# A gated graph network kernel: graph 0's chunks lead both load queues, the weights follow without a wait, and the first slot's rows are centred on GpSimd and turned on TensorE

## The diff under test

It acts on the first slot. The load order of both queues is new; GpSimd centres the rows of groups 0 and 1 (`centre`), into `h0_rows`; the fold of w4 goes from GpSimd to VectorE, and each fold is one instruction in place of four; group 1's first state is turned by TensorE into the r banks, in place of VectorE's transposes and the trip through device memory. On every engine the first slot's instructions are put in another order. The loop is as before, save that `reset` is split in two functions and `r_sums` takes one bank.

```diff
+        SPARE_TURNS = 8
@@ prep_bank
-            return (*z_ps, *r_ps, *agg_ps)[n]
+            return (*z_ps, r_ps[0], *agg_ps, agg_ps[0])[n]
@@ sync
+            sp.dma_start(x_in[0][:, 0], x_groups[0][:, 0, 0]).then_inc(first_x_loaded[0], 16)
+            sp.dma_start(x_in[0][:, NC:RC], x_groups[0][:, 1]).then_inc(first_x_loaded[1], 16)
+            load_mat("u3")
             for s in range(STREAMS):
                 sp.sem_inc(stored[s], 16)
-            for b in range(GB):
-                sp.dma_start(x_in[0][:, NC * b:NC * (b + 1)], x_groups[0][:, b]).then_inc(first_x_loaded[b], 16)
-            load_mat("w4")
-            load_mat("w3")
+            for semaphore, turns in ((h0_blocks_done, KC), (h0_spilled, SPILL), (h0_landed, TURN)):
+                sp.sem_inc(semaphore, turns)
+            for m in ("w4", "w3"):
+                load_mat(m)
             load_x(1, 1)
+            for m in ("w5", "u5"):
+                load_mat(m)
             ...
-            turn_first(1, 1)
             run_slots(slot, sp)
@@ gpsimd
             def fold(m):
                 pool.wait_ge(mat_loaded[m], 16)
-                for c in range(2):
-                    for half in range(2):
-                        ...
-                ins.then_inc(folded_sum, 1)
+                nc.gpsimd.tensor_tensor(rows[m][:, :, 0:D], rows[m][:, :, 0:D], rows[m][:, :, D:2 * D],
+                                        ALU.add).then_inc(folded_sum[m], 1)
+            def centre(n, s, part):
+                pool.wait_ge(first_scale_done, n)
+                for rc in part:
+                    ins = nc.gpsimd.tensor_scalar(h0_rows[s][:, rc], x_in[s][:, rc], inv_std[s][:, rc:rc + 1],
+                                                  shift[s][:, rc:rc + 1], ALU.mult, ALU.add)
+                ins.then_inc(centred_done if n == 1 else h0_done, 1)
             for b in range(GB):
-                first_inv_std(b + 1, 0, range(NC * b, NC * (b + 1)))
-            for m in folded:
-                fold(m)
+                half = range(NC * b, NC * (b + 1))
+                first_inv_std(b + 1, 0, half)
+                centre(b + 1, 0, half)
+            pool.wait_ge(nat_lo_done, GB)
+            fold("w3")
+            fold("w5")
+            sum_biases()
             first_inv_std(GB + 1, 1, range(RC))
-            sum_biases()
+            centre(GB + 1, 1, range(RC))
@@ scalar
+            act.dma_start(x_in[0][:, 1], x_groups[0][:, 0, 1]).then_inc(first_x_loaded[0], 16)
             act.dma_start(rows["adj"][:], ...)
-            act.dma_start(rows["u3"][:], ...)
             ...
-            act.dma_start(rows["w5"][:], ...)
-            act.dma_start(rows["u5"][:], ...)
             ...
                 if j == 1:
-                    act.wait_ge(h0_landed, TURN)
-                    first_state_hi(1)
+                    relu_first_state(1, r_ps)
             ...
             mat_hi(0)
             first_nat_hi(0)
+            first_nat_hi(1)
             mat_hi(1)
-            first_nat_hi(1)
             ...
-            normalise(1)
+            act.wait_ge(h0_done, 2)
+            for b in range(GB):
+                part = slice(NC * b, NC * (b + 1))
+                nc.scalar.activation(nat_hi[1][:, part], h0_rows[1][:, part], ACT.Relu).then_inc(nat_hi_done, 1)
             z_sigmoids(0, 1)
+            relu_state_hi(1, r_ps)
@@ vector
-            for b in range(GB):
-                dve.wait_ge(first_x_loaded[b], 16)
-                first_mean_var(b + 1, 0, halves[b])
+            dve.wait_ge(first_x_loaded[0], 32)
+            first_stats(0, halves[0])
+            first_var_eps(1, 0, halves[0])
+            dve.wait_ge(first_x_loaded[1], 16)
+            first_stats(0, halves[1][:1])
             first_shift(1, 0, halves[0])
+            first_stats(0, halves[1][1:])
+            first_var_eps(2, 0, halves[1])
             mat_lo(0)
-            dve.wait_ge(first_scale_done, 1)
-            centre(0)
+            relu_nat_lo(0, 0)
             first_shift(2, 0, halves[1])
-            first_nat_lo(0)
-            dve.wait_ge(first_scale_done, 2)
-            centre(1)
+            dve.wait_ge(mat_loaded["w4"], 16)
+            nc.vector.tensor_tensor(rows["w4"][:, :, 0:D], rows["w4"][:, :, 0:D], rows["w4"][:, :, D:2 * D],
+                                    ALU.add).then_inc(folded_sum["w4"], 1)
+            relu_nat_lo(0, 1)
             mat_lo(1)
-            first_nat_lo(1)
             ...
-            first_blocks(1, 1)
             ...
-            first_rows_lo(1, 1)
+            for b in range(GB):
+                relu_nat_lo(1, b)
             keep_state(0, lambda c: first_state(0, c))
+            relu_state_lo(1, r_ps)
@@ tensor
             keep_warm(WARM_TURNS)
             turn_mat(0)
-            turn_mat(1)
-            keep_warm(WARM_TURNS)
+            keep_warm(SPARE_TURNS)
+            pe.wait_ge(first_scale_done, 1)
+            keep_warm(SPARE_TURNS // 2)
             pe.wait_ge(mat_hi_set, 1)
             first_aggregate_hi(0)
-            turn_first_rows(0)
+            turn_mat(1)
+            pe.wait_ge(centred_done, 1)
+            turn_first_rows(0, 0, cand_ps)
             first_aggregate_lo(0)
             first_aggregate_hi(1)
-            turn_first_rows(1)
+            pe.wait_ge(h0_done, 1)
+            turn_first_rows(0, 1, cand_ps)
+            turn_mat(2)
             first_aggregate_lo(1)
-            turn_mat(2)
-            turn_mat(3)
             ...
             for o in range(KC):
                 open_cand(0, o)
+            pe.wait_ge(h0_done, 2)
+            for c in range(KC):
+                pe.wait_ge(r_pre_done, c + 1)
+            for b in range(GB):
+                turn_first_rows(1, b, r_ps)
```

More of the change, by code:

```diff
@@ L78, in gated_graph_network @@
         minus_one = sb("minus_one", [P, RC])
-        centred = sb("centred", [P, RC, D])
         x_in = per_stream("x_in", [P, RC, D])
@@ L132, in gated_graph_network @@
         identity_set = sem("identity_set")
-        folded_sum = sem("folded_sum")
+        folded_sum = {m: sem(f"{m}_folded_sum") for m in folded}
         mat_turned = sem("mat_turned")
@@ L370, in _ @@
         def _(act):
+            act.dma_start(x_in[0][:, 1], x_groups[0][:, 0, 1]).then_inc(first_x_loaded[0], 16)
             act.dma_start(rows["adj"][:], adj.rearrange("(c p) k -> p c k", p=P)).then_inc(mat_loaded["adj"], 16)
-            act.dma_start(rows["u3"][:], u3_w.rearrange("(p c) k -> p c k", c=2)).then_inc(mat_loaded["u3"], 16)
             act.wait_ge(blank_set, 1)
             nc.scalar.activation(table_warm[:], table_warm[:], ACT.Sigmoid)
-            act.dma_start(rows["w5"][:], w5_w.rearrange("(p c) k -> p c k", c=2)).then_inc(mat_loaded["w5"], 16)
-            act.dma_start(rows["u5"][:], u5_w.rearrange("(p c) k -> p c k", c=2)).then_inc(mat_loaded["u5"], 16)
             def normalise(s):
@@ L404, in save_agg_hi, with save_shared, reset_gate @@
                     nc.scalar.activation(agg_hi[:, c], agg_ps[c][:], ACT.Copy).then_inc(agg_hi_done, 1)
[L406 to L411, removed]
+            def save_shared(q, c):
+                act.wait_ge(shared_mm, count(q, c))
+                nc.scalar.activation(shared[:, c], z_ps[c][:], ACT.Copy).then_inc(shared_saved, 1)
+            def reset_gate(q):
                 for c in range(KC):
@@ L415, in reset, with save_rh_hi @@
                                          bias=gate_bias[:, 1, c:c + 1]).then_inc(r_done, 1)
+            def save_rh_hi(q):
                 for c in range(KC):
@@ L439, in slot @@
                         nc.scalar.activation(state_hi[back][:, c], h_t[back][:, c], ACT.Copy).then_inc(state_hi_done, 1)
-                save_shared(q)
-                reset(q)
+                for c in range(KC):
+                    save_shared(q, c)
+                reset_gate(q)
+                save_rh_hi(q)
                 act.wait_ge(kept_done, count(q - 1, KC - 1))
@@ L473, in first_nat_hi, with relu_state_hi, relu_first_state @@
                                          ).then_inc(nat_hi_done if c == NC - 1 else first_nat_hi_done, 1)
+            def relu_state_hi(q, banks):
+                for c in range(KC):
+                    act.wait_ge(h0_turned, count(q, c))
+                    nc.scalar.activation(state_hi[q][:, c], banks[c][:], ACT.Relu).then_inc(state_hi_done, 1)
+            def relu_first_state(q, banks):
+                for c in range(KC):
+                    act.wait_ge(state_lo_done, count(q, c))
+                    nc.scalar.activation(first_state(q, c), by_quadrant(banks[c][:]), ACT.Relu).then_inc(h0_t_saved, 1)
             mat_hi(0)
             first_nat_hi(0)
+            first_nat_hi(1)
             mat_hi(1)
-            first_nat_hi(1)
-            for c in range(KC):
-                act.wait_ge(h0_turned, c + 1)
-                nc.scalar.activation(state_hi[0][:, c], cand_ps[c][:], ACT.Relu).then_inc(state_hi_done, 1)
+            relu_state_hi(0, cand_ps)
```

(106 more changed lines are left out.)

## What the kernel has to compute

```python
# x (32, 256, 256): 32 graphs of 256 nodes with 256 features; adj (256, 256)
h = jnp.maximum(_layernorm(x, axis=-1), 0.0)
for _ in range(3):
    a = jnp.einsum('nm,bmd->bnd', adj, h)
    av = jnp.concatenate([a, a], axis=-1)
    z  = sigmoid(av @ w3_w.T + w3_b + h @ u3_w.T + u3_b)
    r  = sigmoid(av @ w4_w.T + w4_b + h @ u3_w.T + u3_b)
    hv = tanh(av @ w5_w.T + w5_b + (r * h) @ u5_w.T + u5_b)
    h  = (1.0 - z) * h + z * hv
out = x + h
```

## The kernel as it stood

| what | value |
|---|---|
| time, median of 3 runs | 828.28 us (828.19 to 828.44) |
| the profiled execution, its own time | 829.69 us |
| its span, first to last instruction | 827.9 us |
| busy: TensorE, VectorE, ScalarE, GpSimd | 99%, 81%, 66%, 5% |
| TensorE's share of the chain that ended last | 95% |
| granted TensorE clock, mean | 0.998 |

### One profiled run, no edit

How to read it: one execution, slowest core, us unless ns; L and a number is a source line. 1 busy time by engine, 2 the same in 40 slices (tenths; PEclk the granted TensorE clock), 3 DMA queues, 4 the chain that set the end, 5 groups by cost and what they waited for, 6 DMA issues and landing times.

```text
span 827.9 us, 12122 instructions
## 1 busy us (share of the span) xinstructions
PE 818.5 (99%) x4120; PEld 685.0 (83%) x4120; DVE 671.4 (81%) x1123; ACT 545.0 (66%) x938; POOL 43.8 (5%) x84
## 2 busy tenths in 40 slices
PE   8999999999999999999999999999999999999997
PEld 6788888888888888888888888888888888888886
DVE  6878888878888887888788887887888788887776
ACT  5767657666675766666776667665776667666664
POOL 4002000010001100011000110001100011000000
PEclk9999999999999999999999999999999999999999
DMA  4252353423442244423434334343343433433213
GB/s 166 75 154 77 102 149 107 125 76 111 149 135 86 77 125 152 127 76 101 136 117 127 101 95 135 115 124 109 106 127 101 129 124 102 127 87 108 86 51 102
DMA packets 71758, 92.75 MB, mean 112 GB/s; under 512 B 6592, under 2 KB 63168, under 8 KB 71744
## 3 DMA queue, kind: packets, MB, share of 16 engines
q1 hardware_dynamic: 70896, 91.12, 36.5%
q10 hardware_dynamic: 848, 1.44, 0.5%
HBM read 51.65 MB, written 40.89 MB: 112 GB/s over the span
## 4 chain that ended last, share of the span: by engine, by line
PE 95%; DVE 2%; ACT 1%; DMA 1%; issue 0%; SPq 0%; DVEq 0%
PE z_ps L743 11%; PE z_ps L737 11%; PE z_ps L739 11%; PE cand_ps L737 10%; PE cand_ps L743 10%; PE cand_ps L739 10%; PE r_ps L737 5%; PE r_ps L743 5%; PE r_ps L739 5%; PE agg_ps L764 5%; PE agg_ps L763 5%; PE agg_ps L767 5%; DMA x_in<-in_x_dram 1%; ACT h_rows L380 0%; ACT z_gate L422 0%
## 5 line engine op out<-in xcount | busy, mean ns | idle before, releaser
L414 ACT ACTIVATE r_gate<-r_gate,gate_bias 128x512 f32<-128x512 f32 x96 | 68.7, 724 | 105.3 <-DVE r_gate L568 105.3
L568 DVE TENSOR_TENSOR r_gate<-r_ps,shared 128x512 f32<-128x512 f32 x96 | 65.1, 685 | 53.8 <-PE r_ps L743 53.8
L404 ACT ACTIVATE agg_hi<-agg_ps 128x512 fp32r<-128x512 f32 x96 | 57.2, 598 | 65.7 <-PE agg_ps L767 65.7
L763 PE MATMUL agg_ps<-adj_hi,nat_hi 128*128 128x256 f32 x376 | 96.4, 280 | 0.0
L764 PE MATMUL agg_ps<-adj_lo,nat_hi 128*128 128x256 f32 x376 | 96.3, 279 | 0.0
L547 DVE TENSOR_TENSOR cand<-z_gate,cand 128x512 f32<-128x512 f32 x94 | 64.6, 688 | 30.1 <-ACT cand L398 30.1
L409 ACT ACTIVATE shared<-z_ps 128x512 f32<-128x512 f32 x96 | 57.1, 594 | 46.5 <-PE z_ps L743 46.5
L398 ACT ACTIVATE cand<-cand_ps,gate_bias 128x512 f32<-128x512 f32 x94 | 63.1, 690 | 34.8 <-PE cand_ps L743 34.8
L578 DVE TENSOR_TENSOR rh_lo<-r_gate,rh_hi 128x1024 fp32r<-128x1024 f32 x48 | 58.8, 1225 | 24.2 <-ACT rh_hi L418 23.7
L739 PE MATMUL z_ps<-state_hi,u_lo 128*128 128x512 f32 x192 | 76.1, 396 | 0.0
L739 PE MATMUL z_ps<-agg_hi,w_lo 128*128 128x512 f32 x192 | 76.0, 396 | 0.0
(11 more groups left out here) (136 smaller groups left out, 1854.5 us busy)
## 6 DMA issues: line engine op xcount, KB each, us to landing
h_scratch<-h_blocks SPq DMA_DIRECT2D x248, 128.0 KB, 2.4
h_rows<-h_scratch SPq DMA_DIRECT2D x47, 512.0 KB, 3.3
x_out<-in_x_dram SPq DMA_DIRECT2D x16, 512.0 KB, 4.5
x_in<-in_x_dram SPq DMA_DIRECT2D x15, 512.0 KB, 5.5
h_t<-h_scratch SPq DMA_DIRECT2D x15, 512.0 KB, 3.3
out_dram<-x_out SPq DMA_DIRECT2D x15, 512.0 KB, 3.0
rows_w<-in_L_gnn_w_w_dram SPq DMA_DIRECT2D x2, 512.0 KB, 8.3
x_in<-in_x_dram SPq DMA_DIRECT2D x2, 256.0 KB, 5.3
```

Source lines behind the costliest of these rows:

```text
L414: nc.scalar.activation(r_gate[:, c], r_gate[:, c], ACT.Sigmoid, bias=gate_bias[:, 1, c:c + 1]).then_inc(r_done, 1)
L568: nc.vector.tensor_tensor(r_gate[:, c], r_ps[c][:], shared[:, c], ALU.add).then_inc(r_pre_done, 1)
L763: pe.matmul(dst, nat_hi[s][:, rc, cols_d], hi["adj"][:, c], start=c == 0, stop=False)
```

## Forecast, written ahead of the run

The prediction took TensorE to bound the loop and rows to bound the start; 2.5 us at the start plus 1.2 us of waits less 1.0 us of transposes made 2.7 us, or 825.5 us, between 823.8 and 828.2 us.

## Measured

The kernel needs nearly the same time, 0.14% less.

| | before | after |
|---|---|---|
| median | 828.33 us (828.19 to 828.52, 20 runs) | 827.29 us (825.85 to 828.87, 20 runs) |
| ratio to before, 95% interval | | 0.9986 (0.9980 to 0.9993) |
| the profiled execution, time and span | 829.69 us, 827.9 us | 826.24 us, 824.4 us |

The median fell by 1.04 us, the fastest run lies 2.48 us under before's median, and the spread grew from 0.33 to 3.0 us. Their difference, 3.45 us, is thus more than the change is worth.

What follows compares the result with a forecast made beforehand.

Steps and rivals of the forecast that it cites:

- What TensorE is ahead by in the first slot, it keeps to the end: Loop: TensorE bounds it, so only the first slot can change the time, and TensorE's lead there should last to the end.
- Graph 0's chunks at the head of both queues let the first aggregate begin near 7 us: Start of first slot: TensorE's first aggregate begins near 7 us in place of 10.00 us, 3 us earlier, not all lasting.
- GpSimd needs 0.6 to 1.1 us for a chunk, and the first state product begins near 12.7 us in place of 15.21 us: 2.5 us gained: First slot: GpSimd centres each 128x256 chunk in 0.6 to 1.1 us; the first state product comes earlier, 2.5 us gained.
- The state of the second slot's graphs by TensorE's transposes: 1.2 us of waits gained, 1.0 us of transposes paid: Graph pair 1's state: waits for rh_lo and state_lo shrink, about 1.2 us gained; eight transposes cost about 1.0 us.
- The way to the other side: Second pair's rows: if a centring takes 2 us on GpSimd, TensorE waits for them and the time is about 830.2 us.
- The three terms: Start and second slot: 2.5 us from the earlier state product, 1.2 us from waits, less 1.0 us for transposes: 2.7 us.

## Looking back

### Why the prediction had the direction right and the size too large

The main cause of the measured outcome: the new order and division of work on the engines takes 1.9 us off the first two slots, and the new load order costs 1.2 us of that in the median. With the load order of before put back into the changed kernel, it took 826.51 us (826.31 to 826.77) where the changed kernel took 827.69 us (826.14 to 830.37) and the kernel before 828.45 us. In some runs of the changed kernel TensorE is needed before its clock has risen, and what then stands ahead of its first aggregate are transposes at half clock: those of adj, and twelve idle ones whose only purpose is to keep it busy so that the clock rises.

Point by point:

- *What TensorE is ahead by in the first slot, it keeps to the end.* Right: from the third slot's aggregate on both kernels take 16.80 us a slot, and the lead of the profiled runs, 3.44 us, stays to 0.01 us.
- *Graph 0's chunks at the head of both queues let the first aggregate begin near 7 us.* In part. It began at 7.04, 7.19 and 7.39 us in three runs, at 8.77 and 10.95 us in two others. The early rows themselves bring little. Graph 0's statistics began at 3.58 us, against 4.47 us with the load order of before in the same kernel; yet the aggregate gained only 0.37 us (7.39 against 7.76; 0.72 us in the fastest trace), since the aggregate needs adj as well, and adj, now second on its queue, was transposed no earlier (from 5.01 against 4.94 us).
- *GpSimd needs 0.6 to 1.1 us for a chunk, and the first state product begins near 12.7 us in place of 15.21 us: 2.5 us gained.* This is the step that failed, in its size, for the median run. A chunk took 0.73 us, and in the profiled run the product began at 12.37 us, 2.84 us earlier than in the one profiled run of before. But of the 1.04 us that the median gained 0.6 us are those of the next step, so that about 0.4 us are left for this one in place of 2.5 us (an estimate, the difference of the two). Two things were not in the term. First, the profiled run of before was itself late: its 829.69 us are 1.36 us above its median. Graph 1's rows set the start of its statistics to 7.92 us there, and to 6.49 us under the same load order in the changed kernel, 1.43 us earlier; an ordinary run of before was not traced, so that these are the same 1.4 us is likely and not shown. Second, the clock. In a run of 827.67 us the granted clock was at full only from 9.35 us on, the transposes of adj and the twelve idle ones that follow ran at half, and the state product began at 13.82 us; with the clock up at 5.18 us it began at 12.03 us and the run took 825.89 us.
- *The state of the second slot's graphs by TensorE's transposes: 1.2 us of waits gained, 1.0 us of transposes paid.* Right in sign, and 0.4 us low. The eight transposes took 1.11 us, the waits for the low parts of the candidate's operand (rh_lo) and of the state (state_lo) are gone, and from the first state product to the third slot's aggregate the changed run takes 33.1 in place of 33.7 us, 0.6 us less, against 0.2 us forecast.
- *The way to the other side, centring so slow on GpSimd (2 us a chunk) that TensorE waits for the second pair's rows.* It did not come: 0.73 us a chunk, and no wait of TensorE there.

The three terms add to 2.7 us, which from 828.28 us is 825.6 us and was put down as 825.5 us. The fastest run comes near it (825.85 us), but by two errors that offset each other: its gain of 2.48 us is some 1.9 us at the start in place of 2.5 us (an estimate, 2.48 less 0.6) and 0.6 us in place of 0.2 us behind it. The median stood at 827.29 us, 1.04 us under before, inside the range given (823.8 to 828.2 us), but in the band of under 0.2%, to which the forecast had given a chance of 0.18. What the forecast took as given was that a moment read from one trace, at the program's start, is the same in every run.

That the moment at which TensorE's clock rises makes most of the delay of a run near the median is shown by one pair of traces, and two altered kernels point the same way. The run of 827.67 us is 1.78 us slower than that of 825.89 us: adj's transposes began 0.33 us later in it, and they and the idle ones behind them, at half clock, took 1.40 us more. With all loads held until the clock was up, the spread of four runs was 0.24 us and the time, less the hold, 826.0 us; as that also moves the loads away from the program's start, it does not exclude late landings. Without any idle transposes ahead of the rows the clock was up at 12.94 us in the traced run and the median rose by 1.0 us over the changed kernel's.

The transposes stand 0.21 or 0.11 us apart, so the traces show two levels of the clock. The Trainium skill (TensorE: Matmul & The Clock Gate, "The HAM clock gate") names two, half and full, 1.2 and 2.4 GHz; the traces agree. In the five traces full clock came between 4.88 and 12.34 us. The same part of the Trainium skill warns that the number of matmuls at half clock differs from run to run of one kernel, and these traces agree.

Late landings are the second part. In the slowest run adj's transposes on TensorE began at 7.62 in place of some 5.1 us; of the 384 packets of 1 KB on ScalarE's queue, which carry graph 0's second chunk and then adj, 95% had landed by 4.36 us (4.35 us in the run of 826.24 us, which was in time), but the last only at 7.25 us (in time: 4.50 us). The Trainium skill (DMA: Bandwidth & Descriptors, "Why a DMA increments its semaphore by 16 and not by 1") says that the engines of one transfer finish independently and the semaphore counts them all; a transfer that is late by its last packets agrees with that. With the weights' loads held until adj had landed, the spread was still 1.85 us, where the changed kernel had 3.0 and 4.2 us; contention with them does not make the spread alone, and whether it makes a part stays open.

Open: why the spread was so small with the load order of before (0.46 us) and with adj loaded ahead of graph 0's second chunk (0.26 us). In both the rows came later (graph 0's statistics at 4.47 and 5.16 in place of 3.58 us), so that a late rise may cost less; that is argued and not shown, as no run of theirs with a late rise was traced. Whether a later landing of adj itself puts off the rise is open too: in the five traces the two late rises, at 9.35 and 12.34 us, follow the two longest waits of TensorE for adj, 0.99 and 3.17 us, but with the weights held the clock was up only at 7.36 us after a wait of 0.45 us. What held up adj's last packets in the slowest run was not found, and of the 1.9 us which part of the new work brings how much was not tried.

### What to carry to other kernels

Once a load is made faster, ask what the next engine's state is at that moment: here an early start that met TensorE at half clock kept 1.0 us in the median where the fastest run gained 2.5 us, and work put in its order only to raise the clock became a delay of about a microsecond in a run whose clock was late. Look at both operands of the first product before one of them is loaded earlier; here the early rows waited for adj. Before a start-up change is priced from a trace, set the profiled run's time beside the median: 1.36 us of the row that this forecast rested on may have been that run's alone.

### What the runs showed of the hardware

- In five runs of one kernel, all with TensorE at work from 1.63 to 4.45 us, its full clock came at 6.29, 5.18, 4.88, 9.35 and 12.34 us where its next wait, for adj, was 0.56, 0.66, 0.81, 0.99 and 3.17 us.
- Twelve transposes of 128x128 took 1.47 us at full clock and 2.77 us at half.
- A 256 KB transfer (adj) second on its queue came some 2.5 us late in one of five traces of the same kernel, through its last packets alone.
- GpSimd's fold of 128x512 in one instruction took 1.29 us, and in four of 128x128 some 2.2 us.
